# Local attention, post-norm and low-rank-corrected FFN on eight cores: half of P transposed by DVE in 32x32 squares, V stationary in the product with P

**Trace summary.** One profiled execution on the slowest core, in us unless ns is written; L12 is line 12 of the kernel. 1 busy time (PEld: TensorE's weight loads), 2 busy tenths in 40 slices (PEclk: granted clock), 3 DMA queues, 4 the chain that ended last, 5 costly groups with the idle time before them and its releaser, 6 DMA issues.

```text
span 1561.3 us, 39015 instructions; the slowest of 8 cores (1554.6 to 1561.3 us)
## 1 busy us (share of the span) xinstructions
PE 1465.6 (94%) x11360; PEld 771.1 (49%) x11360; DVE 1059.0 (68%) x3364; ACT 1049.5 (67%) x2961; POOL 464.2 (30%) x332
## 2 busy tenths in 40 slices
PE   5899999999999999999999999999999999999775
PEld 2344555545555555554554555555455555555442
DVE  3366776776766777677666767767767667766773
ACT  3465667667766766766776676676677667667772
POOL 0041323323322332332332233233233223323332
PEclk9999999999999999999999999999999999999897
DMA  8881212221221221222122122122212212211111
GB/s 244 257 222 58 69 43 60 69 59 45 69 69 35 69 69 45 59 69 59 45 69 68 35 69 68 45 59 69 60 45 68 69 35 69 62 39 46 42 42 54
DMA packets 34428, 110.39 MB, mean 71 GB/s; under 512 B 4208, under 2 KB 4208, under 8 KB 34224
## 3 DMA queue, kind: packets, MB, share of 16 engines
q1 hardware_dynamic: 25920, 92.82, 18.9%
q0 software_dynamic: 8304, 15.08, 5.3%
HBM read 89.40 MB, written 33.55 MB: 79 GB/s over the span
## 4 chain that ended last, share of the span: by engine, by line
PE 79%; ACT 9%; issue 5%; DMA 4%; DVE 1%; ACTq 0%; SPq 0%; DVEq 0%; POOLq 0%
PE dn L498 14%; PE dn L507 14%; PE dn L358 13%; PE dn L372 12%; PE dn L365 9%; ACT x2b L678 5%; PE dn L472 4%; PE sh L438 4%; PE dn L480 3%; PE dn L488 2%; PE sh L460 2%; PE sh L457 2%; DMA wt<-xt 1%; ACT nmr L669 1%; ACT lnv L663 1%
## 5 line engine op out<-in xcount | busy, mean ns | idle before, releaser
L653 ACT ACTIVATE pr<-ms,mneg 128x256 bf16<-128x256 f32 (+1 forms) x1024 | 506.4, 499 | 0.0
L790 DVE CUSTOM_DVE_ANT_0 ms<-sh,mask 128x256 f32<-128x256 f32 (+1 forms) x1024 | 362.0, 415 | 0.0
L945 POOL TENSOR_SCALAR res<-res,rstd,nmr 128x1024 f32<-128x1024 f32 x64 | 76.5, 1195 | 751.9 <-ACT nmr L669 740.4
L818 DVE SCALAR_TENSOR_TENSOR res<-dn,res 128x512 f32<-128x512 f32 x256 | 176.8, 692 | 157.8 <-PE dn L498 138.1
L507 PE MATMUL dn<-wo,aoT 128*128 128x512 bf16 x1024 | 231.5, 379 | 1.4 <-ACT aoT L615 1.4
L358 PE MATMUL dn<-xT,wq 128*128 128x512 bf16 x960 | 230.1, 383 | 1.8 <-ACT xT L685 1.8
L365 PE MATMUL dn<-xT,wk 128*128 128x512 bf16 x960 | 227.0, 379 | 0.0
L498 PE MATMUL dn<-wt,x2T 128*128 128x512 bf16 x976 | 224.7, 384 | 2.2 <-DVE wt L776 2.2
L372 PE MATMUL dn<-wv,xT 128*128 128x512 bf16 x960 | 222.1, 379 | 0.0
L663 ACT ACTIVATE lnv<-mv,eps_c 128x1 f32<-128x1 f32 x128 | 37.6, 294 | 253.4 <-DVE mv L827 249.3
L653 ACT ACTIVATION_READ_ACCUMULATOR pr<-ms,mneg 128x1 f32 x1024 | 197.4, 193 | 0.0
(11 more groups left out here) (99 smaller groups left out, 1726.4 us busy)
## 6 DMA issues: line engine op xcount, KB each, us to landing
res<-x SPq DMA_DIRECT2D x64, 512.0 KB, 5.6
out<-res SPq DMA_DIRECT2D x64, 512.0 KB, 3.4
xT<-xt POOLq DMA_DIRECT2D x56, 256.0 KB, 4.8
wt<-Wo SPq DMA_DIRECT2D x8, 512.0 KB, 5.9
wt<-xt SPq DMA_DIRECT2D x7, 512.0 KB, 5.8
wt<-Wq SPq DMA_DIRECT2D x5, 512.0 KB, 7.0
wo<-Wk SPq DMA_DIRECT2D x4, 512.0 KB, 5.1
wt<-Wk SPq DMA_DIRECT2D x4, 512.0 KB, 5.3
```

What stands on the lines that cost most here:

```text
L653: e.activation(pr[:, n % NP, 256 * hh + lo:256 * hh + 256], ms[:, i % NM, lo:2 * W], AF.Exp, bias=mneg[:, w % 2, h:h + 1], scale=-1.0, acc ...
L790: e.tensor_tensor_reduce(out=ms[:, i % NM, lo:2 * W], in0=quad_banks(j)[hh % 2][:, at + lo:at + 2 * W], in1=mask[:, lo:2 * W], scale=-0.12 ...
L818: e.scalar_tensor_tensor(out=y[:, hs], in0=dn[number[g] % 4][:], scalar=1.0, in1=y[:, hs], op0=ALU.mult, op1=ALU.add).then_inc(s_dd, 1)
```

**Starting point.**

| | before |
|---|---|
| time, median of 3 | 1564.06 us |
| profiled execution, its time | 1562.88 us |
| its span on the slowest core | 1561.3 us |
| TensorE busy | 1465.6 us, 94% |
| DVE busy | 1059.0 us, 68% |
| ACT busy | 1049.5 us, 67% |
| GpSimd busy | 464.2 us, 30% |
| chain that ended last | PE 79%, ACT 9%, issue 5%, DMA 4%, DVE 1% |

**Task.**

```python
# x: (16, 4096, 1024), 16 heads of 64, windows of 128 tokens
q, k, v = x @ Wq + bq, x @ Wk + bk, x @ Wv + bv
# each window of 128 queries sees the keys of its own and the previous window
dots = einsum('bwie,bwje->bwij', q, look_around(k)) * 64 ** -0.5
attn = softmax(where(causal_mask | pad_mask, -big, dots))        # 128 x 256 per head
a    = einsum('bwij,bwje->bwie', attn, look_around(v)) @ Wo + bo
x = layernorm(x + a)
x = layernorm(x + x @ W.T + b + (x @ V_r) @ C.T)
```

**Patch.** For each head, `ms` holds the masked scores negated, and `sums` collects the sums of the exponentials. P is now multiplied by the reciprocal sums on DVE before it is transposed (`scale_p`). Heads 0 to 7 go to `pr0`, are transposed in 32x32 squares by one DVE instruction to `pq`, and 16 plain copies a window on SyncE's DMA queue put the squares in place in `pqT`. Heads 8 to 15 are still transposed on TensorE. The product with V has V stationary and P moving, so that its result comes out transposed; the transposes of the attention output and their bank use go away, and ACT copies the result to `aoT` in two halves. The transposes of x2 move from behind the second projection group to behind the scores. `ms` has 7 buffers instead of 8. In the start, GpSimd casts weight chunks 28 to 39 instead of 32 to 39, and it loads the three biases.

```diff
 # SyncE, once a window
+            def move_squares(w):
+                e.wait_ge(s_tr, w + 1)
+                if w >= 1:
+                    e.wait_ge(s_av, 2 * w)
+                for a in range(4):
+                    for g in range(4):
+                        e.dma_start(out=pqT[32 * g:32 * g + 32, a], in_=pq[32 * a:32 * a + 32, g]
+                                    ).then_inc(s_pt, 16)
 # TensorE, attend(w)
-                for b in range(2):
+                for b in (1, 0):
+                    if b == 0:
+                        e.wait_ge(s_pt, 256 * (w + 1))
 ...
-                                e.matmul(o, pT[:, n % NT, 2 * hh, :],
-                                         v_sb[:, (w - 1) % 8, h * 64:h * 64 + 64],
-                                         start=True, stop=False)
 ...
+                                    t = e.matmul(sh[b][64 * r:64 * r + 64, cols],
+                                                 v_sb[:, (w - 1 + kc) % 8, h * 64:h * 64 + 64],
+                                                 pT[:, j - 2, 2 * (2 * hp + r) + kc, :] if b == 1
+                                                 else pqT[:, :, 2 * h + kc, :],
+                                                 start=(kc == 0 or first(w)), stop=(kc == 1))
 # TensorE, step s
-                if 2 <= s <= NW + 1:
-                    transpose_x2(s - 2)
                 project(s, 2, 3)
                 if 1 <= s <= NW:
                     attend(s - 1)
 ...
                     scores(s, 2)
                     scores(s, 3)
-                    transpose_p(s, 0)
-                    transpose_p(s, 1)
-                if 1 <= s <= NW:
-                    transpose_ao(s - 1)
+                if 2 <= s <= NW + 1:
+                    transpose_x2(s - 2)
 # ACT
             def evict_ao(w):
-                e.copy(aoT[:].rearrange("p c f -> p (c f)"), dn[number[g] % 4][:].bitcast(BF16)
-                       ).then_inc(s_da, 1)
+                for b in (1, 0):
+                    e.wait_ge(s_av, 2 * w + 2 - b)
+                    e.copy(aoT[:, 4 * b:4 * b + 4, :].rearrange("p c f -> p (c f)"), sh[b][:]
+                           ).then_inc(s_ao, 1)
 # ACT, exps(w, j)
+                    if j < 2:
+                        to = pr0[:, :, 2 * h + lo // W:2 * h + 2, :].rearrange("p g k i -> p k g i")
+                        p = ms[:, i % NM, lo:2 * W].rearrange("p (k g i) -> p k g i", g=4, i=32)
 # ACT, step s (evictions shown as in the new order)
                     exps(s, 0)
+                evict(s, 2, 3)
+                if 1 <= s <= NW:
+                    evict_ao(s - 1)
+                if s < NW:
+                    exps(s, 1)
+                evict(s, 3, 4)
                 if 2 <= s <= NW + 1:
                     evict_x2(s - 2)
 # DVE
-            def normalise(w):
 ...
-                    e.tensor_tensor(
-                        out=ao[:, b * 512:(b + 1) * 512].rearrange("p (h f) -> p h f", h=8),
-                        in0=sh[b][:].rearrange("p (h f) -> p h f", h=8),
-                        in1=rec[:, w % 2, b * 8:(b + 1) * 8].unsqueeze(2).broadcast_to([128, 8, 64]),
-                        op=ALU.mult).then_inc(s_ao, 1)
+            def scale_p(w, half):
+                e.wait_ge(s_e, H * w + 8 * half + 8)
+                hs = slice(8 * half, 8 * half + 8)
+                e.reciprocal(out=rec[:, w % 2, hs], in_=sums[:, w % 2, hs]).then_inc(s_rec, 1)
+                e.wait_ge(s_rec, 2 * w + half + 1)
+                for h in range(8 * half, 8 * half + 8):
+                    if half == 0:
+                        p = pr0[:, :, 2 * h:2 * h + 2, :]
+                    else:
+                        p = pr[:, h // 4 - 2, 256 * (h % 4):256 * (h % 4) + 256]
+                    e.tensor_scalar(out=p, in0=p, scalar1=rec[:, w % 2, h:h + 1], scalar2=None,
+                                    op0=ALU.mult).then_inc(s_sc, 1)
+
+            def transpose_squares(w):
+                e.wait_ge(s_sc, H * w + 8)
+                if w >= 1:
+                    e.wait_ge(s_pt, 256 * w)
+                e.transpose(out=pq[:].rearrange("p g k i -> p (g k i)"),
+                            in_=pr0[:].rearrange("p g k i -> p (g k i)")).then_inc(s_tr, 1)
 # DVE, step s
-                if 1 <= s <= NW:
-                    normalise(s - 1)
 ...
                     mask_max(s, 2)
-                    evict_p(s, 1)
+                    scale_p(s, 0)
                     mask_max(s, 3)
-                evict(s, 4, 6)
-                fold(s, 4)
+                    transpose_squares(s)
 ...
+                evict(s, 4, 6)
+                fold(s, 4)
+                for w in ffn_of(s):
+                    add_and_stats(1, w, "WF", s_y2p)
+                if s < NW:
+                    scale_p(s, 1)
+                fold(s, 5)
                 if 1 <= s <= NW:
                     add_and_stats(0, s - 1, "WO", s_y1p)
```

More of the change, by code:

```diff
@@ L20 @@
 NEG = -1.0e30
-NP = 3
-NT = 4
-NM = 8
+NM = 7
 NR = 5
@@ L81, in build_program @@
     ms = S("ms", [128, NM, 2 * W], F32)
-    pr = S("pr", [128, NP, D], BF16)
-    pT = S("pT", [128, NT, NCH, W], BF16)
-    ao = S("ao", [128, D], BF16)
+    pr0 = S("pr0", [128, 4, 16, 32], BF16)
+    pq = S("pq", [128, 4, 16, 32], BF16)
+    pqT = S("pqT", [128, 4, 16, 32], BF16)
+    pr = S("pr", [128, 2, D], BF16)
+    pT = S("pT", [128, 2, NCH, W], BF16)
     aoT = S("aoT", [128, NCH, W], BF16)
@@ L141, in build_program @@
     s_rec = sem("s_rec")
+    s_tr = sem("s_tr")
+    s_pt = sem("s_pt")
+    s_sc = sem("s_sc")
     s_ao = sem("s_ao")
@@ L185, in wait_cast @@
     def wait_cast(e, i):
-        if i >= 32:
-            e.wait_ge(s_cp, i - 31)
+        if i >= 28:
+            e.wait_ge(s_cp, i - 27)
         else:
@@ L254, in build_program @@
         count_fold(s, 1)
-        if 2 <= s <= NW + 1:
-            count(("XT", s - 2), "ACT")
         for g in qkv_groups(s, 2, 3):
@@ L262, in build_program @@
         count_fold(s, 3)
-        if s < NW:
-            count(("PT", s, 0), "ACT")
-            count(("PT", s, 1), "DVE")
-        if 1 <= s <= NW:
-            count(("AT", s - 1), "ACT")
+        if 2 <= s <= NW + 1:
+            count(("XT", s - 2), "ACT")
+        if s == 1:
+            count(("B", 0), "DVE")
+            count(("B", 1), "DVE")
         for g in qkv_groups(s, 4, 6):
@@ L274, in build_program @@
         count_fold(s, 5)
-        if s == 1:
-            count(("B", 0), "DVE")
-            count(("B", 1), "DVE")
         if 1 <= s <= NW:
@@ L288, in load_chunk @@
             def load_chunk(i):
-                if i >= 3:
-                    e.wait_ge(s_raw[home(i - 3)], landed(i - 3))
+                if i >= 5:
+                    e.wait_ge(s_raw[home(i - 5)], landed(i - 5))
                 if i >= 28:
@@ L299, in _ @@
                 load_chunk(i)
-                if i == 9:
-                    for src, dst in [(bq_h, bqc), (bk_h, bkc), (bv_h, bvc)]:
-                        e.dma_start(out=dst[:], in_=src[:, :]).then_inc(s_bias, 16)
             def load_wf(c):
@@ L334, in _ @@
                                 ).then_inc(s_res[w % NR], 16)
+                if s < NW:
+                    move_squares(s)
                 if s == 0:
@@ L447, in attend @@
                     e.wait_ge(s_dd, nth["V", w // STW, 3, 1])
-                for b in range(2):
+                for b in (1, 0):
+                    if b == 0:
+                        e.wait_ge(s_pt, 256 * (w + 1))
                     for j in range(2 * b, 2 * b + 2):
[L450 to L456, removed]
-                                e.matmul(o, pT[:, n % NT, 2 * hh, :],
-                                         v_sb[:, (w - 1) % 8, h * 64:h * 64 + 64],
-                                         start=True, stop=False)
-                            t = e.matmul(o, pT[:, n % NT, 2 * hh + 1, :],
-                                         v_sb[:, w % 8, h * 64:h * 64 + 64],
-                                         start=first(w), stop=True)
+                        if b == 1:
+                            g = ("PT", w, j)
+                            e.wait_ge(s_da if evicted_by[g] == "ACT" else s_dd, nth[g])
+                        for hp in range(2):
+                            cols = slice((2 * (j % 2) + hp) * W, (2 * (j % 2) + hp + 1) * W)
+                            for kc in range(1 if first(w) else 0, 2):
+                                for r in range(2):
+                                    h = 4 * j + 2 * hp + r
+                                    t = e.matmul(sh[b][64 * r:64 * r + 64, cols],
[3 more added lines that the diff above has]
+                                                 start=(kc == 0 or first(w)), stop=(kc == 1))
                     t.then_inc(s_av, 1)
@@ L470, in transpose_p @@
                     if c % 2 == 0:
-                        e.wait_ge(s_e, 4 * n + c // 2 + 1)
-                    t = e.transpose(bank[:, c * W:(c + 1) * W], pr[:, n % NP, c * W:(c + 1) * W],
```

(95 more changed lines are left out.)

**After the run.** The change makes the kernel slower: 1646.41 us (median of 4 runs, lowest 1632.76) against 1564.68 us. The forecast was 1485 us, within 1445 to 1540.

A forecast was written before the change was run, and what follows sets the result against it. TensorE was taken to bound the steady part at 21.0 to 21.9 us a window; with 0.3 for DVE holding banks, about 21.8, 1.2 less, over 64 windows 79 us: 1485 us, range 1445 to 1540.

The forecast's parts named there:

- TensorE's relief: TensorE, steady window: less 1.45 us of transposes and 0.57 us of wait, plus 0 to 0.9, from 23.0 to 21.0-21.9 us.
- wait for x2b: TensorE's one regular gap, 0.57 us a window; moving the transposes of x2 behind the scores was to hide it.
- my two cases: TensorE's 32 products with V: 1.8 us if pairs of column halves run one after the other, 0.9 if they overlap.
- The saving: TensorE loses 16 transposes of P, about 1.0 us, and 8 of the attention output, about 0.45: 1.45 us a window.
- DVE's load: DVE per window: 16.2 - 2.0, plus 2 to 4 for 16 scalings and 2.1 for the transpose: 18.3 to 20.3 us.
- I leave 0.3 us for that: Allowance per window for part of DVE's queue holding banks, as DVE comes close to TensorE; window about 21.8 us.
- one step's gain by 64: Whole kernel: 1.2 us less a window over 64 windows, 79 us, giving 1485 us.
- The strongest way to a slower time: Slow scalings and transpose: DVE needs over 23.5 us a window and holds TensorE's banks, about 1600 us; slower 0.09.
- The copies: Copies of the squares: they have most of a window to land; no time was added for them.

**Why the prediction was wrong.**

The main cause: the change put about 4.2 us of DVE work into each regular step (busy 16.18 to 20.41 us), in series with ACT and TensorE in two closed loops: chains of operations on several engines, each waiting for the one before, that lead from a point of one step to the same point of the next. They set the step at 23.66 us, where TensorE, which set 22.96 before, needs 21.8. Shortening DVE's transpose to a quarter took 0.68 us off the step, and shortening a GpSimd instruction, which ended a collision with DVE, took 0.74; both together took 1.48, to 22.18 us, and the kernel to 1537.01 us, 1.7% below the kernel before the change. There TensorE leads the chain that ended last again (71%, DVE 4%; with the change as it is 10% and 41%). Both edits leave work out, so that this is a measure of what these two cost and not a repair.

Point by point:

- **TensorE's relief came, near the weak end.** I forecast that it would need 21.0 to 21.9 us a step; it is busy for 21.78. Its wait for x2b (the bf16 copy of the normalised attention sum), 0.57 us, went away. Sixteen products with V as stationary operand take 0.57 us (before 0.46), so by my two cases pairs of column halves mostly overlap. Even so its busy time fell by only 0.61 us. The saving was sized a little high, since 16 transposes took 0.89 us from their start to the next group's, not 1.0. And each of the four new waits lays bare the end of the group before it: a projection group counts 1.89 us in front of a wait, and starts the next group after 1.74 otherwise.
- **DVE's load was slightly low.** I forecast 18.3 to 20.3 us; it is 20.41. The transpose of 2048 columns took 2.31 us (forecast about 2, for which no row of the kernel before stood), eight scalings of 256 columns 1.66 (0.21 each, inside 0.13 to 0.25). The other eight took 2.44.
- **The step that failed** is "I leave 0.3 us for that": I took the busiest engine's sum, 21.5, added 0.3 for waits on DVE's queue, and called it the step. The waits are 23.66 - 21.78 = 1.9 us. Only one of them, 0.67 us, is the wait for a bank held by DVE that I had in mind; the others are for DVE's maxima (0.32 us), ACT's eviction of P (0.49) and ACT's copy to aoT (0.48). These engines work in order and wait for each other in loops, and what counts is the length of the longest loop. The first one runs: statistics of the attention sum on DVE at 984.2 us; ACT's norm factors, x2b, eviction of P, eight exponentials and aoT, until 993.1; DVE's scaling, maxima, transpose, both sums with their statistics and the other scaling, until the same point of the next step at 1007.8. That is 8.9 + 14.7 = 23.6 us. ACT is 64% busy and looks free; with x2b cut to an eighth, 1.24 to 0.50 us, which leaves DVE's work alone, the step fell by 0.73 us.
- **A second loop hid behind the first.** With the transpose cut to a quarter, which is 1.6 us of DVE, only 0.68 came back, because a loop of 22.98 us through TensorE's FFN, DVE's sums and scaling, and ACT took over. It does not hold the transpose. With both shortenings together TensorE's own work, 21.41 us and short waits for ACT, was the third limit, as the chain of that run says. The collision lies in both loops, and 0.74 of its 0.78 us came back; of x2b's 0.74 it was 0.73. With the scaling of heads 8 to 15 cut to 2 of 256 columns, 1.0 of 1.3 us came back.
- **A collision had no term.** One of the eight scalings of heads 8 to 15 took 1067 ns instead of 281 while GpSimd scaled the output (979.76 us, for 1.39). With GpSimd's instruction cut to 32 columns all eight took 1.66 us again. The Trainium skill, page "SBUF — State Buffer", section "Who interferes with whom", says that a VectorE instruction in a two-port mode and a GpSimd instruction take the shared port pair for the whole instruction, one blocking the other fully. The trace agrees in the main: one instruction is held until GpSimd is about done (980.2 + 1.07 against 979.76 + 1.39), the others keep their pace. Two of those start inside GpSimd's recorded time, at 979.8 and 980.0; GpSimd's own instruction went from 1.19 us before the change to 1.39, which would fit a late start behind them, but that is not shown. Nor does the trace name the mode in which DVE ran.
- **Start and tail were not in the sum.** I multiplied one step's gain by 64. The start became 13.1 us longer: in the first step the product with V waited 7.06 us for the copies, and the first FFN group waited 5.77 us for weights that DVE folds, before 2.17. The tail, whose steps have no projections, became 18.4 us longer, with DVE's added work and TensorE waits of about 5 us in the open. With all copies but the first window's gone the tail was 1.6 us shorter; no run splits start or tail further.
- **The strongest way to a slower time** named DVE holding TensorE's banks, at over 23.5 us of DVE work. The step did pass 23.5 us, but with DVE busy for only 20.4.
- **The copies were rightly left out** of the regular step: with all but the first window's gone, it stayed at 23.62 us. They are near, though. SyncE needs 10.0 us for the 16 issues, each lands 1.9 us after its issue begins, and the product with V waited for them in 10 of the 56 regular steps, up to 0.88 us; with 1.3 us less scaling it did so in 34, up to 2.25 us.
- **Not tried:** another order of DVE's queue, where the scaling of heads 8 to 15 now stands ahead of the attention sum, and 8 buffers for the masked scores instead of 7. DVE waited 0.62 us a step for such a buffer, but ACT, which frees it, worked almost without a gap from 985.0 to 993.0 us, so the trace does not put this wait in the loop.

The Trainium skill, page "Perfetto Trace Analysis", section "Identifying the Most-Contended Engine", advises to find the engine with the highest occupancy and to optimize it first, and to judge TensorE by its weight loads and the arithmetic done rather than by matmul busy time. After the change TensorE's weight loads fill 43% of the span and DVE is busy for 82%, so by that rule DVE would come first. The runs agree as far as DVE's transpose won 0.68 us a step, but they won as much on ACT (61% busy) and GpSimd (30%).

The tail shows a further cost. The columns are stretch, length, busy us (count) of PE, PEld, DVE, ACT and POOL, then the mean granted clock of TensorE as a share of 2.4 GHz, DMA share and GB/s:

```profile
1500.00:1502.60 2.60, 1.89 (x22) 1.10 (x21) 2.49 (x10) 0.57 (x3) 1.39 (x1) 1.00 0.18 51
1502.60:1508.00 5.40, 0.46 (x4) 0.24 (x5) 5.10 (x17) 2.16 (x5) 0.00 (x0) 0.86 0.25 78
1508.00:1510.00 2.00, 1.72 (x30) 1.52 (x32) 1.23 (x8) 2.00 (x6) 1.81 (x2) 0.50 0.95 305
1513.20:1518.50 5.30, 5.30 (x19) 1.97 (x16) 4.62 (x18) 5.30 (x19) 0.41 (x1) 0.66 0.00 0
1518.50:1521.60 3.10, 2.28 (x25) 1.33 (x24) 2.99 (x11) 0.01 (x1) 0.00 (x0) 1.00 0.09 24
```

The timeline of TensorE there:

```profile
1508.01 0.64 PE L472 MATMUL sh<-pT,v_sb 128*64 128x128 bf16 x8 [4.95 <-DVE mneg L798]
...
1513.21 5.38 PE L513 MATMUL dn<-wo,aoT 128*128 128x512 bf16 x16
```

In the wait of 4.95 us for DVE the granted clock fell from 1.00 (2.4 GHz) to 0.50 (1.2 GHz); it came back to 1.00 by the end of the output projection, which took 5.3 us instead of the 3.55 of a regular step. The next wait, 5.16 us, shows the same. So a wait costs TensorE more than its own length here. Over the whole tail the mean clock was 0.75, before the change 0.84; how much of the tail's 18.4 us this makes was not separated.

**What to carry to other kernels.**

When work moves from the busiest engine to one with room, don't compare sums of busy time: follow the loop of in-order work through the engines from one step to the same point of the next, and add what the move puts into it. After the longest loop look for the second, since it bounds what any single repair gives back. Price the start and the tail by themselves; work that hides under projections in a regular step is in the open there.

**What the runs showed that I had not expected.**

- One of eight DVE scalings of 256 bf16 columns took 1067 ns instead of 281 beside a GpSimd scaling of 1024 fp32 columns. Cutting the GpSimd instruction to 32 columns won 0.74 us a step.
- A DVE scaling costs 0.14 us at 2 columns (eight in 1.14 us) and 0.21 at 256 (eight in 1.66): two thirds of it do not depend on the columns.
- Each 32 KB copy inside SBUF holds SyncE's queue for about 0.6 us, 16 of them for 10.0 us, and lands 1.9 us after its issue begins. In the open, as in the tail, 11.4 us pass from the first issue (1519.48) to the product that uses the squares (1530.88).
